# Destination terms of the edges: one matmul with three parts side by side and a VectorE sum, in the attention passes of a graph network

**Trace summary.** One profiled execution on the slowest core, in us unless ns is written; L12 is line 12 of the kernel. 1 busy time (PEld: TensorE's weight loads), 2 busy tenths in 40 slices (PEclk: granted clock), 3 DMA queues, 4 the chain that ended last, 5 costly groups with the idle time before them and its releaser, 6 DMA issues. The chain is left out here.

```text
span 7506.3 us, 86034 instructions
## 1 busy us (share of the span) xinstructions
PE 4150.2 (55%) x18333; PEld 2761.1 (37%) x18333; DVE 3876.8 (52%) x10890; ACT 2164.0 (29%) x6875; POOL 3679.3 (49%) x3694
## 2 busy tenths in 40 slices
PE   2555555555564555555555974555555755555558
PEld 1344444444443333333332462222222522222236
DVE  5555555655564555555556763444434444344346
ACT  0455555555533334333432220000000400000004
POOL 1344444444415445444442206666766166666651
PEclk8666677777786777777777986766666866677679
DMA  2222222222213333333332033333333133332222
GB/s 68 84 76 75 78 77 78 78 78 78 78 60 92 84 84 85 85 86 85 85 86 73 6 105 87 86 87 86 90 89 87 62 87 89 87 87 86 86 74 71
DMA packets 285595, 601.88 MB, mean 80 GB/s; under 512 B 70343, under 2 KB 143621, under 8 KB 285526
## 3 DMA queue, kind: packets, MB, share of 16 engines
q0 software_dynamic: 169408, 465.22, 22.9%
q1 hardware_dynamic: 106038, 126.74, 5.3%
q10 hardware_dynamic: 10080, 9.18, 0.4%
HBM read 554.68 MB, written 46.19 MB: 80 GB/s over the span
## 5 line engine op out<-in xcount | busy, mean ns | idle before, releaser
L842 POOL DMA_INDIRECT work<-rows_gat,idx_ring x1760 | 1748.3, 993 | 2089.1 <-ACT arena L1116 1298.9
L842 POOL DMA_INDIRECT work<-rows_gin,idx_ring x1760 | 1771.8, 1007 | 1227.2 <-issue 1012.9
L1044 PE MATMUL psum<-work,hot 128*128 128x256 f32 x3520 | 1400.9, 518 | 1295.5 <-issue 836.3
L1044 PE MATMUL psum<-arena,hot 128*128 128x258 f32 (+1 forms) x3520 | 1284.6, 501 | 1369.2 <-DVE arena L904 1270.7
L904 DVE SCALAR_TENSOR_TENSOR arena<-arena,step_same,psum 128x256 f32 x1760 | 845.1, 480 | 1575.3 <-remote 544.8
L1044 PEld LDWEIGHTS psum<-work,hot 128*128 128x128 f32 x3520 | 730.1, 240 | 1966.3 <-issue 1419.2
L1044 PEld LDWEIGHTS psum<-arena,hot 128*128 128x128 f32 x3520 | 779.9, 246 | 1677.9 <-DVE arena L904 845.3
L904 DVE SCALAR_TENSOR_TENSOR arena<-arena,psum 128x129 f32 (+1 forms) x2640 | 955.5, 390 | 845.9 <-remote 610.7
L1093 ACT ACTIVATE arena<-hot,arena 128x128 f32<-128x128 f32 x2640 | 793.3, 387 | 412.6 <-issue 382.0
L1116 ACT ACTIVATE arena<-work,arena 128x129 f32<-128x129 f32 (+1 forms) x2640 | 891.9, 425 | 11.1
L1082 ACT COPY idx_ring<-step_idx 128x8 int32 (+1 forms) x444 | 84.7, 193 | 2597.3 <-DMA work<-rows_gin,idx_ring 2494.5
(11 more groups left out here) (236 smaller groups left out, 3301.3 us busy)
## 6 DMA issues: line engine op xcount, KB each, us to landing
arena<-dl_rows SPq DMA_DIRECT2D x220, 256.0 KB
work<-rows_gat,idx_ring POOLq DMA_INDIRECT x1760
work<-rows_gin,idx_ring POOLq DMA_INDIRECT x1760
rows_gat<-work SPq DMA_DIRECT2D x49, 130.0 KB, 1.8
rows_gat<-work SPq DMA_DIRECT2D x49, 129.0 KB, 2.1
x_rows<-arena ACTq DMA_DIRECT2D x49, 128.0 KB, 2.2
work<-x_rows SPq DMA_DIRECT2D x49, 128.0 KB, 2.1
x_rows<-arena SPq DMA_DIRECT2D x49, 128.0 KB, 1.9
```

The costliest lines, as they stand in the source:

```text
L842: nc.gpsimd.indirect_dma_start(ring[:, c, j], None, table, bass.IndirectOffsetOnAxis(ap=idx_ring[:, c, j:j + 1], axis=0)).then_inc(rows_in ...
L1044: nc.tensor.matmul(sums(j), pick[:, (c - 2) % RING, j], rhs, start=True, stop=True)\
```

**Timings so far.**

| what | value |
|---|---|
| time, median of 3 | 5860.35 us (5856.4 to 5873.81) |
| span of the profiled execution | 7506.3 us |
| busy in the span: TensorE matmuls, VectorE, GpSimd, ScalarE | 4150.2, 3876.8, 3679.3, 2164.0 us |
| 500 us of pass e1 (from 900 us): TensorE, VectorE, ScalarE, GpSimd | 277.68, 298.14, 294.08, 241.59 us busy |
| 500 us of pass e2 (from 2800 us): the same | 267.29, 266.21, 197.63, 246.42 us busy |

**Task.**

```python
def gat_layer(x, W, a_l, a_r, b, src, dst, num_nodes):
    heads, d = a_l.shape
    z = (x @ W).reshape(num_nodes, heads, d)
    el = jnp.einsum('nhd,hd->nh', z, a_l)
    er = jnp.einsum('nhd,hd->nh', z, a_r)
    e = el[src] + er[dst]
    e = jnp.where(e > 0, e, NEG_SLOPE * e)
    m = jax.ops.segment_max(e, dst, num_segments=num_nodes)
    ex = jnp.exp(e - m[dst])
    s = jax.ops.segment_sum(ex, dst, num_segments=num_nodes)
    alpha = ex / s[dst]
    msg = z[src] * alpha[:, :, None]
    out = jax.ops.segment_sum(msg, dst, num_segments=num_nodes)
    return out + b[None, :, :]
```

**Patch.** Per tile one matmul with the three parts as its columns (12 with two heads, 6 with one, formerly 3 times 4 or 2) replaces the three accumulating ones, so a step has 8 such matmuls instead of 24. The parts land side by side in PSUM, and a new VectorE reduction adds them into `at_edge`, which now lies in SBUF. The reduction stands where the first use of `at_edge` stood, and the following four pieces each move behind one add more. TensorE's next step waits for the reduction instead of the last reader of `at_edge`.

```diff
--- before.py
+++ after.py
@@ -781,20 +781,21 @@
         weighted = take(2 * GS * heads * unit).rearrange("p (r j n) -> p r j n", r=2, j=GS)
         pick_t = take(GS * P).bitcast(BF16).rearrange("p (r j e) -> p r j e", r=2, j=GS)
         dl_ring = take(GS * P).bitcast(BF16).rearrange("p (r n) -> p r n", r=2)
-        edge = take(10 * G4).rearrange("p (n j h) -> p n j h", n=10, j=GS)
+        edge = take(12 * G4).rearrange("p (n j h) -> p n j h", n=12, j=GS)
         lift = take(RING * G4).rearrange("p (r j h) -> p r j h", r=RING, j=GS)
         run_max = take(2 * heads * (GS + 1)).rearrange("p (r h j) -> p r h j", r=2, h=heads)
         kept_max = take(2 * heads * (GS + 1)).rearrange("p (r h j) -> p r h j", r=2, h=heads)
         known = take(6 * G4).bitcast(BF16).rearrange("p (r i j n) -> p r i j n", r=2, i=3, j=GS)
         scale = take(RING * G4).rearrange("p (r j h) -> p r j h", r=RING, j=GS)
         top, lifted, slope, drop_a, drop, term, term_s, gap, gap_c, weight = (edge[:, n] for n in range(10))
+        at_edge = edge[:, 10:12].rearrange("p a j h -> p (a j h)").rearrange("p (j n) -> p j n", j=GS)
         assert low <= AGG0
     pick = core.hot[:].rearrange("p r (j d) -> p r j d", j=GS)
     idx_ring = core.idx_ring
 
     TURNED = 3 - heads
     turned = core.psum[:, 0:TURNED * G4 * P].rearrange("p (r n) -> p r n", r=TURNED)
-    at_edge = core.bank(4, GS * 2 * heads).rearrange("p (j n) -> p j n", j=GS)
+    edge_parts = core.bank(4, GS * 6 * heads).rearrange("p (j i n) -> p j i n", j=GS, i=3)
 
     sum_banks = (5, 6, 7)
     late = heads == 1
@@ -815,10 +816,10 @@
     with ExitStack() as st:
         names = ("idx_set pick_set terms_set masked_set turned_done top_read max_set edge_done gap_set "
                  "weight_set scale_set dl_free weighted_set lifted_set slope_set run_set part_set kept_set drop_set "
-                 "fall_set term_set score_set edge_read").split()
+                 "fall_set term_set score_set edge_read edge_whole").split()
         (idx_set, pick_set, terms_set, masked_set, turned_done, top_read, max_set, edge_done, gap_set,
          weight_set, scale_set, dl_free, weighted_set, lifted_set, slope_set, run_set, part_set, kept_set,
-         drop_set, fall_set, term_set, score_set, edge_read) = sems(
+         drop_set, fall_set, term_set, score_set, edge_read, edge_whole) = sems(
             nc, st, " ".join(f"{name}_{x}" for x in names))
 
         rows_in = [core.stack.enter_context(nc.semaphore(f"{name}_rows_in{r}")) for r in range(RING)]
@@ -984,26 +985,30 @@
                                             kept_max[:, r, :, 1:GS + 1], ALU.subtract).then_inc(fall_set, 1)
 
                     dve.wait_ge(edge_done, s)
+                    nc.vector.tensor_reduce(at_edge, edge_parts.rearrange("p j i n -> p j n i"), AX.X, ALU.add)\
+                        .then_inc(edge_whole, 1)
+                add(4)
+                if mid:
+                    dve.wait_ge(edge_whole, s)
                     nc.vector.tensor_tensor(term, ring[:, (c - 1) % RING, :, el0:el0 + heads],
                                             at_edge[:, :, 0:heads], ALU.add).then_inc(term_set, 1)
-                add(4)
+                add(5)
                 if mid:
                     dve.wait_ge(term_set, s)
                     nc.vector.scalar_tensor_tensor(term_s, term, SLOPE, term, ALU.mult, ALU.max)\
                         .then_inc(score_set, 1)
-                add(5)
+                add(6)
                 if mid:
                     dve.wait_ge(score_set, s)
                     nc.vector.tensor_tensor(gap, term_s, at_edge[:, :, heads:2 * heads], ALU.subtract)\
                         .then_inc(edge_read, 1)
-                add(6)
+                add(7)
                 if mid:
                     dve.wait_ge(edge_read, s)
 
                     ge(dve, weight_set, s - 1)
 
                     nc.vector.tensor_scalar(gap_c, gap, 30.0, None, ALU.min).then_inc(gap_set, 1)
-                add(7)
 
             if attend:
                 nc.vector.memset(run_max, 0.0)
@@ -1061,11 +1066,10 @@
                     pe.wait_ge(max_set, s)
                     pe.wait_ge(dl_free, s)
 
-                    ge(pe, edge_read, s - 1)
+                    ge(pe, edge_whole, s - 1)
                     for j in range(GS):
-                        for i in range(3):
-                            last = nc.tensor.matmul(at_edge[:, j], pick_t[:, (c + 1) % 2, j],
-                                                    known[:, (c + 1) % 2, i, j], start=(i == 0), stop=(i == 2))
+                        last = nc.tensor.matmul(edge_parts[:, j], pick_t[:, (c + 1) % 2, j], known[:, (c + 1) % 2, :, j],
+                                                start=True, stop=True)
                     last.then_inc(edge_done, 1)
                 if old:
                     for j in range(first, GS):
```

**Forecast.** It took VectorE to set the first pass, and gathers about as slow as VectorE in the second. Terms +27 + 7 - 5 = +29 us gave near 5889 us, shaded to 5882 us, range 5780 to 5925 us.

**Effect.** Run time went up by 0.73%.

The changed kernel takes 5908.2 us (median of 4; 5906.98 to 5909.45) against 5861.85 us before in the same runs: 46 us more, a ratio of 1.0073 with a 95% interval of [1.0059, 1.0088]. Run again on another chip beside a kernel before of 5859.35 us, it took 5914.86 us (5893.78 to 5923.79), ratio 1.0087 [1.0071, 1.0102]. So it is slower by 0.6 to 1.0 per cent.

A forecast was written before the change was run, and what follows sets the result against it.

The forecast's parts named there:

- The wait behind the edge matmuls is the recording's, not the time's: Both attention passes: most of VectorE's 581.2 and 688.0 us wait is the profile's own delay, shrinking there, not in the time.
- VectorE sets the first pass: First attention pass, 110 steps: without the wait behind the edge matmuls, VectorE sets the pace.
- The reduction costs 0.25 and 0.20 us: VectorE, each step: 96 elements take 0.25 us in the first pass (27 us), 48 take 0.20 us in the second.
- The gathers cover two thirds of it in the second pass, 7 us remain: Second attention pass: of 22 us of reductions perhaps a third, 7 us, is paid, as gathers cover the rest.
- The shorter small matmuls give 5 us: TensorE: 16 fewer small matmuls save 0.5 us a step, of which 0.05 us a step counts, 5 us.
- The exponentials' input comes one add later: Second pass: the exponentials' input comes one add, 0.3 to 0.5 us, later; no separate term in the sum.
- +27 + 7 - 5 = +29 us: Whole kernel: reductions in the first and second pass, less the gain from fewer small matmuls; near 5889 us.
- the 34 us forecast: VectorE's reductions over both attention passes: the forecast's 27 us in the first and 7 us in the second.
- the last term: The -5 us in the sum: sums behind the removed small matmuls come earlier, 0.05 us a step.
- The shading: Whole kernel: the forecast lowered from near 5889 us to 5882 us for the possible gain.
- The chance kept for a gain: If 1 us a step of the wait is real, 147 us goes, less 49 us reductions: 5762 us; faster 0.31.

**Why the direction was right and the size half.**

The measured outcome is +46 us (+55 us on another chip). Its main cause is on VectorE: the new reduction and the shift of the four pieces behind it lengthen a queue that stands in a closed loop in both attention passes (the first, with two heads, and the second, with one). With 8 matmuls instead of 24 but without the reduction and the shift, the kernel took only 6 us more than before; the remaining 40 us and more come with those two. With the reduction taken out of the changed kernel and the rest left, the loss was 25 us. By the lengths of the steps the longer queue is worth about 32 us; of the rest a part goes with TensorE's granted clock, and why that falls was not shown.

**"The wait behind the edge matmuls is the recording's, not the time's": right, for a wrong reason.** The wait is gone from the recording (span 5906.4 us), and the time grew. That one recording was also some 190 us longer in each of the two plain sum passes, which have no such matmuls (1312 and 1316 us against 1122 and 1123 us). But I had tied the wait's size to the number of small matmuls: the changed kernel with each wide matmul done three times has 24 a step again, and its recording shows no such wait. Why that one recording of the kernel before was 28% long stays open.

**"VectorE sets the first pass": right, but not by itself.** In the changed kernel it is busy 1103.17 of 1174.00 us there. TensorE waits 2.41 us a step for VectorE before it can transpose, and VectorE's next first add waits for the sums behind the transposes. So the transposes, and with them TensorE's clock, are part of the loop; that was left out. The change in the first pass alone cost 32 us.

**"The reduction costs 0.25 and 0.20 us": right as durations (249 and 200 ns), too much as a price.** Instructions of VectorE overlap: the next one started 0.17 us after it in the first pass. With the piece that now stands behind the last add, a step's queue grew by 0.16 us in the first pass and 0.13 us in the second, or 110 x 0.16 = 18 us and 110 x 0.13 = 14 us. The Trainium skill (Vector Engine (DVE) Microarchitecture Reference, "Measured stream behaviour on trn2") has about 75 ns for an instruction after queue overlap and 1.04 ns an element, by which 96 elements would be an estimated 0.175 us; the trace agrees with its 0.17 us.

**"The gathers cover two thirds of it in the second pass, 7 us remain": the step that failed most plainly.** The second pass lost 13 us in the recordings (1127.8 us without the change there, 1140.6 us with it) and 14 us by the times, the whole of what VectorE's queue grew in length. Gathers set that pass, but one in eight is held while VectorE makes the one-hot matrix and ends 0.82 us after it. Everything that VectorE does between reading the rows and the one-hot matrix moves that end: the time for which gathers were held summed to 38 us without the change, 46 us with it, 56 us with the reduction done twice, and the pass grew to 1147.9 us in the last. With the reduction done ahead of the wait for the rows, and the four pieces at their old places, the pass took 1130.0 us. The Trainium skill (SBUF — State Buffer, "SBUF: two separate sides") tells of a port pair that VectorE and GpSimd share under an exclusive lock: of a VectorE instruction with two SBUF inputs and a GpSimd operation that reads SBUF, the one that starts first keeps the pair for its whole length. The trace agrees in that gathers that start ahead of the comparison are not held (185, none above 0.97 us), nor are those that start during a reduction from PSUM (236, none above 0.96 us); that the lock is the cause was not tried.

**"The shorter small matmuls give 5 us": failed in both directions.** They gave more than that on VectorE: its way from the first add to the fourth fell from 2.45 us with 24 matmuls to 2.17 us with 8, 0.28 us a step or 31 us in the first pass. But TensorE was granted a lower clock, and the transposes gave that back: 2.42 us from the one-hot matrix to the first add at 0.93 of the full clock, 2.72 us at 0.88, 0.30 us a step. Alone, 8 matmuls for 24 came out 6 us slower. In the changed kernel it is worse: with each wide matmul done three times its time was 29 us over the kernel before, about the 32 us of VectorE's two terms, and 17 to 26 us less than the change. Of the 17 us, 6 to 11 us lie in a stage behind the second pass that the change does not touch, but that was longer in that one recording (559.9 us against 549.0 to 553.6 us in all others). In the first pass, where the clock was seen to act, the change took 1177.2 and 1194.2 us in its two recordings and this run 1172.8 us: 4 to 21 us go with the clock there, net of what the matmuls save.

**"The exponentials' input comes one add later": named, but left without a price.** An add of the first pass is 0.60 us (two instructions), not 0.3 us. In the kernel before, this shift alone cost 58 us at a low clock (0.797 to 0.809). There it stands with 24 small matmuls, and VectorE takes 2.54 us from its first add to the fourth; why the clock falls is not settled. Late weights from ScalarE are not the way: ScalarE is busy for 1071.37 of 1174.00 us of the changed kernel's first pass, but TensorE waited for it only 2.8 us there, and as little with the shift alone. So the prices of reduction, shift and matmuls are not additive (33, 58 and 6 us alone, 46 to 55 us together), and how much of the change's loss is the shift's own can't be given to better than the 19 us that it brought with 8 matmuls and no reduction.

**The sum.** +27 + 7 - 5 = +29 us, shaded to +22 us. By the runs it is +18 (reduction and shift on VectorE, first pass), +14 (second pass) and +14 to +23 (matmuls and clock together, as what is left of 46 and 55). The first two add up to 32 us against the 34 us forecast, but by luck: the first was 9 us too high and the second 7 us too low. The wrong sign of the last term is most of the difference, and in the first measurement 6 to 11 us of it are the stage behind the second pass. The shading went the wrong way. The chance kept for a gain, a real wait behind the matmuls, was about a real thing, but 0.28 us a step and not 1 us, and the clock took it.

**What to carry to other kernels.**

An instruction moved to the busiest in-order queue costs its distance to the next start, in every pass in which that queue lies in a loop, also where another engine sets the pace: ask what the queue does between the arrival of that engine's data and the next thing that releases or disturbs it. Work taken from an engine with a granted clock is not simply saved: look at the clock and at the engine's long instructions (here the transposes) before counting it. Where one recording is much longer than the time, compare stages with a near variant whose recording fits its time.

**What the runs showed of the hardware.**

- A GpSimd gather that is held by VectorE's 1.22 us one-hot comparison, having started during it, ends 0.82 us (median) after that comparison, in every recording: in the change's it took up to 2.00 us instead of 0.95 us. Gathers that started ahead of the comparison, or during VectorE's reductions from PSUM (up to 1.21 us each), took no more than 0.97 us.
- The granted clock moves by 2 to 3 per cent between variants of one kernel. The time does not follow it from variant to variant: the kernel before with 8 small matmuls took 5868.62 us at 0.787 to 0.808, the change with each wide matmul done three times 5893.44 us at 0.813 to 0.814. TensorE's clock in the first pass was between its two levels of 1.2 and 2.4 GHz by turns, on average 0.88 of the higher one in the change and 0.93 with 16 redundant small matmuls a step, with which the transposes' busy time was 34 us shorter, that of the sums 21 us shorter, and the loss against the kernel before 29 us instead of 46 to 55 us. In both, TensorE had waited about 2.4 us a step for VectorE ahead of the transposes.
- Within one kernel the time also goes with the clock: the changed kernel's runs on one chip lay between 5893.78 us at 0.801 and 5923.79 us at 0.788.
